# Two PSUM multiplications per job replaced by ScalarE copies and one VectorE multiplication in SBUF

## The diff under test

In every quad but the first and the 31 in which GpSimd multiplies (so in 80 of 112), ScalarE copies chunks (0,0) and (0,1) from PSUM to `prod0`. VectorE multiplies chunks (1,0) and (1,1) out of PSUM as before, then waits for the two copies and multiplies both chunks in place in `prod0` by one instruction of 128x2048, whose three operands all lie in SBUF. TensorE waits for ScalarE's copy where it needs a PSUM buffer that ScalarE empties. The adds follow VectorE's last instruction of the job.

```diff
+def wide(m):
+    return m > 0 and HALVES[m][0][0] == "quad" and m not in GPSIMD_MULTIPLIES
+
+def by_scalar(m, h, c):
+    return by_gpsimd(m, h, c) or wide(m) and h == 0
...
+        def both_chunks(m):
+            return mult[:, multiplier_of(m) % MBUF, 0, :].rearrange("p (c n) -> p c n", n=CH).unsqueeze(2).to_broadcast(
+                [128, 2, 2, CH])
...
         @block.scalar
-                    if by_gpsimd(m, h, c):
+                    if by_scalar(m, h, c):
                         act.wait_ge(t_ready, i + 1)
                         nc.scalar.activation(prod0[:, m % P0BUF, c], tps[:, i % TBUF], ACT.Copy).then_inc(taken, 1)
...
         @block.gpsimd
-                    pool.wait_ge(prod_ready, dve_before(end))
+                    pool.wait_ge(prod_ready, vector_through(m))
...
         @block.tensor
-                        if by_gpsimd(*CHUNKS[i - TBUF]):
-                            pe.wait_ge(taken, gpsimd_before(i - TBUF + 1))
+                        if by_scalar(*CHUNKS[i - TBUF]):
+                            pe.wait_ge(taken, taken_before(i - TBUF + 1))
                         else:
-                            pe.wait_ge(prod_ready, dve_before(i - TBUF + 1))
+                            pe.wait_ge(prod_ready, VECTOR.index(CHUNKS[i - TBUF]) + 1)
...
         @block.vector
                 for i, (h, c) in enumerate(chunks_of(m), chunks_before(m)):
-                    if by_gpsimd(m, h, c):
+                    if by_scalar(m, h, c):
                         continue
...
+                if wide(m):
+                    dve.wait_ge(taken, taken_before(chunks_before(m + 1)))
+                    into = prod0[:, m % P0BUF]
+                    nc.vector.tensor_tensor(into, into, both_chunks(m), ALU.mult).then_inc(prod_ready, 1)
```

More of the change, by code:

```diff
@@ L94, in by_gpsimd, with taken_before, vector_through @@
     return (h, c) == (0, 0) and m in GPSIMD_MULTIPLIES
+def wide(m):
+    return m > 0 and HALVES[m][0][0] == "quad" and m not in GPSIMD_MULTIPLIES
+def by_scalar(m, h, c):
+    return by_gpsimd(m, h, c) or wide(m) and h == 0
 def gpsimd_before(i):
     return sum(by_gpsimd(*chunk) for chunk in CHUNKS[:i])
-def dve_before(i):
-    return i - gpsimd_before(i)
+def taken_before(i):
+    return sum(by_scalar(*chunk) for chunk in CHUNKS[:i])
+VECTOR = []
+for m in range(NH):
+    VECTOR += [(m, h, c) for h, c in chunks_of(m) if not by_scalar(m, h, c)]
+    if wide(m):
+        VECTOR.append((m, 0, None))
+def vector_through(m):
+    return sum(op[0] <= m for op in VECTOR)
 def gpsimd_adds_before(m):
@@ L248, in wait_for_products @@
                 end = chunks_before(m + 1)
-                sp.wait_ge(prod_ready, dve_before(end))
+                sp.wait_ge(prod_ready, vector_through(m))
                 if gpsimd_before(end):
@@ L346, in _ @@
                             wait_for_multiplier(pool, m)
-                        pool.wait_ge(taken, gpsimd_before(i + 1))
+                        pool.wait_ge(taken, taken_before(i + 1))
                         nc.gpsimd.tensor_tensor(into[:, c], into[:, c], multiplier(m, h, c),
@@ L436, in sum_half @@
                     end = chunks_before(m + 1)
-                    pe.wait_ge(prod_ready, dve_before(end))
+                    pe.wait_ge(prod_ready, vector_through(m))
                     if gpsimd_before(end) > gpsimd_before(end - 2):
```

## What the kernel has to compute

```python
# x: (2048, 32, 64), kernel: (64, 496, 64)
row, col = np.triu_indices(32, k=1)
p = x[:, row]
q = x[:, col]
out = jnp.einsum('bni,oni,bno->bn', p, kernel, q)   # (2048, 496)
```

## Where the time went without the edit

| | us |
|---|---|
| median of 3 runs | 570.51 |
| lowest, highest | 570.36, 571.81 |
| the profiled execution | 571.38 |
| its span in the profile | 569.6 |
| ScalarE busy in the span (49 instructions) | 43.2 |
| an add by DMA, median from issue to landing | 9.1 |

### Profiler output for the unedited kernel

How to read it: one execution, slowest core, us unless ns; L and a number is a source line. 1 busy time by engine, 2 the same in 40 slices (tenths; PEclk the granted TensorE clock), 3 DMA queues, 4 the chain that set the end, 5 groups by cost and what they waited for, 6 DMA issues and landing times.

```text
span 569.6 us, 21569 instructions
## 1 busy us (share of the span) xinstructions
PE 560.3 (98%) x10144; PEld 197.4 (35%) x10144; DVE 533.2 (94%) x467; ACT 43.2 (8%) x49; POOL 453.2 (80%) x154
## 2 busy tenths in 40 slices
PE   7999999999999999999999999999999999999996
PEld 1323433433343333333333333333333343333331
DVE  3998899999999999999999999999999999999995
ACT  1101100000000000001000100000000000001000
POOL 1999999859777888788887779597777977779594
PEclk9999999999999999999999999999999999999999
DMA  8977485745853755749999656576585575675621
GB/s 271 405 238 193 113 212 106 197 108 167 204 121 87 192 155 110 185 107 295 339 339 294 187 131 167 120 164 154 104 241 118 118 185 129 168 182 121 181 61 53
DMA packets 38489, 99.97 MB, mean 176 GB/s; under 512 B 3968, under 2 KB 21376, under 8 KB 33792
## 3 DMA queue, kind: packets, MB, share of 16 engines
q0 software_dynamic: 5184, 37.75, 33.6%
q1 hardware_dynamic: 30768, 56.37, 29.7%
q10 hardware_dynamic: 2448, 4.46, 2.1%
HBM read 56.10 MB, written 4.72 MB: 107 GB/s over the span
## 4 chain that ended last, share of the span: by engine, by line
PE 90%; DVE 4%; DMA 3%; POOL 1%; issue 1%; SPq 1%; ACT 0%; ACTq 0%; POOLq 0%; DVEq 0%
PE tps L376 69%; PE rps L444 19%; DVE prod L487 3%; PE tps L384 2%; DMA prod<-prod 2%; DMA xs<-x_t 1%; POOL prod L363 1%; POOL prod L349 0%; SPq L283 0%; ACT sums L307 0%; ACT prod L317 0%; SPq L282 0%; SPq L260 0%; ACTq L309 0%; DVE sums L492 0%
## 5 line engine op out<-in xcount | busy, mean ns | idle before, releaser
L487 DVE TENSOR_TENSOR prod<-tps,mult 128x1024 f32<-128x1024 f32 x433 | 495.6, 1218 | 27.9 <-PE tps L376 26.8
L376 PE MATMUL tps<-xs,weights 64*32 64x512 f32 x7680 | 455.1, 591 | 3.2 <-DMA xs<-x_t 2.2
L363 POOL TENSOR_TENSOR prod<-prod 128x2048 f32<-128x2048 f32 x76 | 348.6, 4601 | 86.9 <-DVE prod L487 84.7
L376 PEld LDWEIGHTS tps<-xs,weights 64*32 64x32 f32 x7680 | 147.2, 106 | 282.9 <-DVE prod L487 137.2
L444 PE MATMUL rps<-prod,ones_quad 64*32 64x512 f32 x1792 | 123.1, 589 | 0.8 <-DMA prod<-prod 0.8
L349 POOL TENSOR_TENSOR prod<-prod,mult 128x1024 f32<-128x1024 f32 x31 | 76.3, 2463 | 5.3 <-ACT prod L317 5.3
L317 ACT ACTIVATE prod<-tps 128x1024 f32<-128x1024 f32 x31 | 31.8, 1025 | 434.9 <-PE tps L376 434.9
L444 PEld LDWEIGHTS rps<-prod,ones_quad 64*32 64x32 f32 x1792 | 37.9, 107 | 59.4 <-issue 54.7
L361 POOL DMA_DIRECT2D prod<-prod x36 | 31.5, 875 | 15.7 <-DVE prod L487 11.8
L487 DVE TENSOR_TENSOR prod<-tps,xs 128x1024 f32<-128x1024 f32 x32 | 37.6, 1219 | 3.2 <-PE tps L376 3.0
L444 PE MATMUL rps<-prod,ones_pair 64*32 64x512 f32 x384 | 27.2, 590 | 0.0
(11 more groups left out here) (6 smaller groups left out, 0.7 us busy)
## 6 DMA issues: line engine op xcount, KB each, us to landing
prod<-prod POOLq DMA_DIRECT2D x36, 1024.0 KB, 9.1
mult<-x_multipliers SPq DMA_DIRECT2D x21, 1024.0 KB, 6.9
xs<-x_t SPq DMA_DIRECT2D x31, 512.0 KB, 13.0
weights<-w_t SPq DMA_DIRECT2D x112, 128.0 KB, 5.6
sums_t<-sums ACTq DMA_DIRECT2D x17, 256.0 KB, 3.3
weights<-w_t SPq DMA_DIRECT2D x24, 64.0 KB, 5.3
mult<-x_multipliers SPq DMA_DIRECT2D x4, 256.0 KB, 5.9
xs<-x_t SPq DMA_DIRECT2D x2, 256.0 KB, 4.7
```

The costliest lines, as they stand in the source:

```text
L363: nc.gpsimd.tensor_tensor(total, total, other, ALU.add).then_inc(added, 1)
L376: last = nc.tensor.matmul(tps[32 * q:32 * q + 32, buf, row, :], weights[E * row:E * row + E, slot, at:at + 32], x_part(row, k, c), start=T ...
L487: nc.vector.tensor_tensor(into, tps[:, i % TBUF], multiplier(m, h, c), ALU.mult).then_inc(prod_ready, 1)
```

## A guess before measuring

TensorE bounded the kernel before; after the change, GpSimd's work and VectorE's new multiplications in sequence: 607 us, or 638 with DMA issues, some 15 us on top, TensorE stalls and later adds unpriced, put at 645 us, range 600 to 695.

## Timing with the edit

New time over old: 1.2573, so slower.

| | before | after |
|---|---|---|
| median, us | 570.43 (567.99 to 571.81, 4 runs) | 716.11 (711.61 to 721.05, 4 runs) |
| profiled execution, its span | 571.38, 569.6 | 715.61, 713.8 |
| mean granted TensorE clock | 1.000 | 0.949 |

The change makes the kernel slower: ratio 1.2573, 95% interval 1.2522 to 1.2624, or 146 us more. The time lies 21 us above the predicted range.

What follows compares the result with a forecast made beforehand.

Steps and rivals of the forecast that it cites:

- The main cause: VectorE's new multiplication and GpSimd's adds and multiplications, all on SBUF: expected unable to run at once; slower given 0.82.
- the sum: GpSimd's 348.6 + 76.3 us and VectorE's 80 x 2.27 = 182 us, one after the other: 607 us.
- the DMA issues: GpSimd's 31.5 us of DMA issues, added to the 607 us to make 638 us.
- 15 us on top: Start and end of the kernel: some 15 us added to the summed work.
- TensorE's stalls: VectorE, waiting for an add of 4601 ns, leaves chunks in three PSUM buffers, so TensorE stalls; no size given.
- the later adds: GpSimd now starts each add after the last and longest multiplication; no size given.
- way to a faster kernel: VectorE and GpSimd run side by side and TensorE's last waits go: 565 us, chance of faster 0.13.
- VectorE's saving: VectorE drops 160 multiplications of 1218 ns and gains 80 of 2270 ns: 13 us less work.
- The size of the new instruction: VectorE's 128x2048 multiplication, estimated from 512 and 1024 elements: 1218 + 1052 = 2270 ns.
- TensorE was busy nearly always before: From 200 to 300 us of the kernel before, TensorE was taken as busy all the time, bounding it.
- ScalarE had room for 160 more copies: ScalarE gains 160 copies of 1025 ns, 164 us, which it was said to have room for.

## Afterwards

### Why the prediction was right in its direction and wrong in its size

**The main cause was named rightly.** The prediction expected that VectorE's new instruction, with both inputs in SBUF, can't run beside GpSimd's adds and multiplications. It can't: 45 of the 80 new instructions started while one of these ran and ended 2.15 us after it was through, against 2.28 us for one alone. That is 90 us of waiting on VectorE itself. With GpSimd's instructions cut to 16 elements the kernel took 601.25 us instead of 716.11, so 115 of the 146 us hang on this exclusion. The 25 us beyond the 90 go with the cut as well: VectorE was idle 96 us of its span, against 73 with GpSimd's instructions cut. After such a wait TensorE stands still, out of PSUM buffers, and its clock then falls to the lower level (0.50, for 73 us of the run), so that its matmuls were busy 605.5 us in place of 571.5. How the 25 us divide between the standstill and the clock wasn't measured. The Trainium skill, page "SBUF — State Buffer", section "SBUF: two separate sides", says that whichever of the two starts first keeps the shared ports for its whole instruction, and that for a VectorE operation with two SBUF inputs this holds only against GpSimd operations that read SBUF. Both clauses are borne out here: with each add done in two halves the new instruction waited for the end of one half alone and the kernel fell to 654.07 us, and with two write-only memsets, 3.6 us together, in place of each add, 41 of the 80 new instructions began during a memset and took 2278 to 2284 ns.

**The step that failed is the sum.** The prediction laid GpSimd's work and the new multiplications end to end (607 us, 638 with the DMA issues) and put 15 us on top. That makes 622 or 653 us; the 645 lie between them and follow from neither. Such a sum is the time if the two fill it without gaps and the pair of them sets the end. But GpSimd idles: 464.3 us busy in a span of 713.8, and 1% of the chain that ended last, which is 54% VectorE and 34% TensorE. GpSimd waits for the new, last multiplication before its adds (214 us in all), and an add begins just when the multiplication ends, so the next multiplication, mostly 2.1 us later, meets it half done. VectorE pays for those meetings with 90 us on top of its own 528 us of work, and it idles another 96 us waiting, nearly all of it for TensorE, which in turn waits for VectorE to empty PSUM. The prediction named TensorE's stalls and the later adds, but gave them no price, and it left out the fall of the clock altogether. Its 31.5 us of DMA issues had no place in the sum: six of the 36 issues overlapped a new multiplication that took its usual 2.28 us, and lasted 865 to 878 ns, as ever.

**A second cost was missing.** The prediction's way to a faster kernel was that without the exclusion it would end at 565 us. With GpSimd's instructions cut to 16 elements, and so without the exclusion, the changed kernel took 601.25 us, and the kernel before with the same cut 568.51: 33 us are the change's own. Most of them come from the place of the new instruction. For 2.28 us VectorE takes no chunk out of PSUM. If the next job's first two chunks go to ScalarE, nobody notices; if that job isn't of the changed kind, they lie behind the long instruction, and three buffers are soon full. That is so for 40 of the 80. Keeping each one back until just ahead of VectorE's chunks of the next job whose first chunks go to ScalarE, with nothing else changed, gave 573.92 us, so 27 of the 33 us are this. Where the other 5 come from wasn't separated, and this order was run only with GpSimd's instructions cut.

**VectorE's saving was overrated.** It was put at 160 x 1218 - 80 x 2270 = 13 us. The size of the new instruction was right (2280 ns alone), but successive multiplications overlap a little, so 1218 ns is the length of one and not its price: before, 433 of them were busy 495.6 us together, 1145 ns each. Without the exclusion VectorE was busy 527.9 us against 533.2 before, 5 us less. That TensorE was busy nearly always before, and that ScalarE had room for 160 more copies, was right.

### What to carry to other kernels

Before moving a VectorE operand from PSUM to SBUF, see what GpSimd does at that time: here a VectorE multiplication with both inputs in SBUF and a GpSimd instruction that reads SBUF went one at a time, and whichever started second waited. A sum of busy times is then no forecast (607 us summed, 716 measured); look at when the one releases the other, since an instruction that triggers its rival can run into it next time. And an engine that empties a short ring of buffers does its long instructions best where another engine empties the next ones.

### What the runs showed of the hardware

- The exclusion works in both directions and by whole instructions: an add of some 4.58 us took 6.48 us behind a multiplication in progress (six of 76 adds, 6.40 to 6.72 us), a multiplication of 2.28 us up to 6.65 us behind GpSimd. After a wait the multiplication needs 2.15 us, 0.13 us less than alone.
- GpSimd's memset of 128x2048 (1.81 us) doesn't hold up such a multiplication (41 began during one and took 2278 to 2284 ns), its add of 128x2048 does. Its DMA issues of 0.87 us neither held one up nor were held up, where six of them overlapped one.
- A standstill of TensorE costs more than its own length where the clock falls behind it: after 3.00 us of waiting before 322.45 us, the granted clock was 0.50 from 324 to 326 us, and 24 matmuls ran there against 48 in 2 us at full clock.
